# A three-layer decoder block on one core: other places in the engines' lists, value preparations in row pairs, turns of the head sums with 36 columns

## What was changed

The four transposes of a unit's head sums become four products with 36 columns of the identity, four groups of nine, so that only the nine used columns of each head come out, and VectorE reads them side by side. The value preparations are issued two steps at a time: both banks are taken first, and the products of rows 0 to 63 and of rows 64 to 127 alternate. The places of many steps on the common scale are changed, a table `MOVED` adds a shift for single batches of a kind of step, and the engines' own shifts get some other values. The amount of scores, head sums, exponentials and cross-attention is the same.

In the diff, the entries of `MOVED` that are zero are left out.

```diff
--- before.py
+++ after.py
@@ -238,9 +238,9 @@
 
 
         HEADS_AT, O_TURN = 9.2, 2.2
-        O_FULL, W_OUT, NORM1, X1T = 1.56, 1.6, 2.19, 0.87
-        EVERY, C_EXP, C_SUM, C_PT, C_OUT = 2.9, 1.43, 2.0, 3.9, 5.3
-        LAST_EXP, LAST_SUM, LAST_PT, LAST_OUT = 0.86, 1.3, 2.45, 3.35
+        O_FULL, W_OUT, NORM1, X1T = 1.54, 1.6, 2.19, 0.87
+        EVERY, C_EXP, C_SUM, C_PT, C_OUT = 2.9, 1.43, 2.0, 4.16, 5.3
+        LAST_EXP, LAST_SUM, LAST_PT, LAST_OUT = 0.86, 1.3, 2.45, 3.44
         NORM2 = 3.43
 
         def order():
@@ -252,43 +252,43 @@
                     c = PER_U * (u + 1) + 0.1
                     at += [(c, "heads_a", u), (c + 0.1, "heads_b", u), (c + 0.2, "o_turn", u)]
                 else:
-                    at += [(c, "heads_a", u), (c + 1.0, "heads_b", u), (c + O_TURN, "o_turn", u)]
+                    at += [(c, "heads_a", u), (c + 1.01, "heads_b", u), (c + O_TURN, "o_turn", u)]
             for b in range(B):
                 a = PER_B * (b - 1) + -0.61
                 if b == 0:
                     a = -60
                 if b <= 1:
                     at += [(a, "xT", b)]
-                    at += [(a + 1.3 + (1, 1.0)[b] * t, "qkv", T * b + t) for t in range(T)]
-                    at += [(a + (5, 5.2)[b], "v_copy", b), (a + (5.0, 5.0)[b], "qk_stats", b), (a + (7.2, 7.92)[b], "qk_norm", b),
-                           (a + (8.7, 8.61)[b], "split_a", b), (a + (10.2, 10.2)[b], "split_b", b)]
+                    at += [(a + 1.3 + (1, 0.52)[b] * t, "qkv", T * b + t) for t in range(T)]
+                    at += [(a + (5, 5.2)[b], "v_copy", b), (a + (5.0, 4.87)[b], "qk_stats", b), (a + (7.2, 8.31)[b], "qk_norm", b),
+                           (a + (8.7, 8.61)[b], "split_a", b), (a + (10.2, 10.9)[b], "split_b", b)]
                 if b == 0:
                     at += [(a + 2.4, "half_stats", 0), (a + 3.4, "half_norm", 0), (a + 5.1, "half_split", 0)]
                     at += [(a + 9, "bound_in", 0), (a + 10.4, "bound", 0), (a + 11, "turn", 0), (a + 11.2, "turn", 1),
                            (a + 11.4, "guard", 0)]
-                    at += [(1.5 * j - 5.9, "turn", j) for j in range(2, HP)]
+                    at += [(1.5 * j - 5.48, "turn", j) for j in range(2, HP)]
                 elif b == 1:
-                    at += [(a + 12.0, "bound_in", b), (a + 14.2, "bound", b), (PER_B * b - 0.1, "guard", b)]
+                    at += [(a + 12.0, "bound_in", b), (a + 15.99, "bound", b), (PER_B * b - 0.1, "guard", b)]
                 else:
                     a = PER_B * (b - 1)
-                    at += [(a - 7.3, "xT", b)]
+                    at += [(a - 7.42, "xT", b)]
                     at += [(a - 6.1 + 0.94 * t, "qkv", T * b + t) for t in range(T)]
                     at += [(a - 0.86, "qk_stats", b), (a + 0.11, "qk_norm", b), (a + 4.7, "v_copy", b),
-                           (a + 1.6, "split_a", b), (a + 2.9, "split_b", b), (a + 4.4, "bound_in", b),
+                           (a + 1.6, "split_a", b), (a + 2.91, "split_b", b), (a + 4.4, "bound_in", b),
                            (a + 6.3, "bound", b), (PER_B * b - 0.1, "guard", b)]
                 a = PER_B * b + PER_B - PER_U + HEADS_AT + O_TURN + O_FULL
                 if b == B - 1:
                     a = PER_B * b + PER_B + 4.57
                     for half in range(2):
-                        c = a + 1.0 * half
-                        at += [(c, "o_full_half", half), (c + 0.88, "w_out_half", half), (c + 3.6, "norm1_half", half),
-                               (c + 4.42, "x1T_half", half)]
-                    first, every, steps = a + 5.1, 1.0, (0.65, LAST_EXP, LAST_SUM, LAST_PT, LAST_PT + 0.1, LAST_OUT)
+                        c = a + 0.21 * half
+                        at += [(c, "o_full_half", half), (c + 1.55, "w_out_half", half), (c + 3.6, "norm1_half", half),
+                               (c + 5.02, "x1T_half", half)]
+                    first, every, steps = a + 5.1, 1.0, (0.31, LAST_EXP, LAST_SUM, LAST_PT, LAST_PT + 0.1, LAST_OUT)
                 else:
                     at += [(a, "o_full", b), (a + W_OUT, "w_out", b), (a + W_OUT + NORM1, "norm1", b),
                            (a + W_OUT + NORM1 + X1T, "x1T", b)]
-                    first, every = a + W_OUT + NORM1 + X1T + 1.4, (EVERY, 1.9)[b == B - 2]
-                    steps = (0.62, C_EXP, C_SUM, C_PT, C_PT + 0.1, C_OUT)
+                    first, every = a + W_OUT + NORM1 + X1T + 1.4, (EVERY, 1.83)[b == B - 2]
+                    steps = (0.54, C_EXP, C_SUM, C_PT, C_PT + 0.1, C_OUT)
                 for t in range(T):
                     n, c = T * b + t, first + every * t
                     at += [(c, "cross", 2 * n), (c + steps[0], "cross", 2 * n + 1), (c + steps[1], "cross_exp", n),
@@ -296,24 +296,27 @@
                            (c + steps[4], "pT", 2 * n + 1), (c + steps[5], "cross_out", n)]
                 c = first + every * (T - 1) + steps[5]
                 if b == B - 1:
-                    at += [(c - every + 0.05, "stats2_most", b), (c - every + 1.1, "norm2_most", b)]
-                at += [(c + 0.01, "stats2", b), (c + (NORM2, 1.4)[b == B - 2], "norm2", b)]
-            at += [(-54.9 + 0.1 * n if n < 2 else -54 + 0.25 * n if n < PREP_ACT else 0.7 + 1.55 * (n - PREP_ACT),
+                    at += [(c - every + 0.04, "stats2_most", b), (c - every + 1.1, "norm2_most", b)]
+                at += [(c + 0.01, "stats2", b), (c + (NORM2, 1.08)[b == B - 2], "norm2", b)]
+            at += [(-54.9 + 0.1 * n if n < 2 else -54 + 0.25 * n if n < PREP_ACT else 0.7 + 2.61 * ((n - PREP_ACT) // 2) + 0.1 * (n % 2),
                     "prep", n) for n in range(PREP)]
             for n in range(FPREP):
-                at += [(PER_B * (B - 1) + 0.7 + 4.23 * n, "fw_quant", n), (PER_B * (B - 1) + 3.05 + 4.23 * n, "fwT", n)]
+                at += [(PER_B * (B - 1) + 0.7 + 3.99 * n, "fw_quant", n), (PER_B * (B - 1) + 3.05 + 3.99 * n, "fwT", n)]
             return at
 
-        AT = order()
+        OF_A_BATCH = {"mask": HP, "heads_a": G, "heads_b": G, "o_turn": G, "cross": 2 * T, "pT": 2 * T, "qkv": T,
+                      "cross_exp": T, "cross_sum": T, "cross_out": T}
+        MOVED = {
+            ("heads_a", 0): -0.46, ("o_turn", 0): 0.38, ("w_out", 1): -0.04, ("x1T", 0): -0.52, ("cross", 0): -0.38,
+            ("cross", 1): 0.09, ("cross_sum", 2): 0.33, ("cross_sum", 3): -0.01, ("pT", 0): 0.33, ("pT", 2): -0.24,
+            ("stats2", 1): 0.37, ("norm2", 1): -0.19, ("norm2", 2): 0.1, ("norm2", 3): 0.72, ("xT", 3): -0.34,
+            ("qkv", 1): 0.29, ("qk_norm", 1): -0.4, ("split_a", 1): 0.32, ("split_b", 1): 0.7, ("bound_in", 2): -0.35,
+            ...
+        }
+        AT = [(c + MOVED.get((kind, n // OF_A_BATCH.get(kind, 1)), 0), kind, n) for c, kind, n in order()]
 
         def order_of(shifts):
 
             moved = sorted((c + (shifts.get(kind, 0) if c > -20 else 0), kind, n) for c, kind, n in AT)
             return [(kind, n) for _, kind, n in moved]
 
-        DVE_SHIFTS = {"o_turn": 0.21, "w_out": -0.21, "cross_out": -0.11, "norm2": -0.34, "qkv": 0.19, "qk_stats": -0.07, "qk_norm": -0.14, "split_b": -0.29}
-        ACT_SHIFTS = {"xT": 0.17, "qkv": -0.19, "qk_norm": -0.55, "split_a": -0.51}
-        POOL_SHIFTS = {"mask": -0.39, "cross_sum": 0.11, "stats2": 0.28, "qk_stats": -0.06}
+        DVE_SHIFTS = {"o_turn": 0.21, "w_out": -0.21, "cross_out": -0.11, "norm2": -0.34, "qkv": 0.19, "qk_stats": -0.07, "qk_norm": -0.14, "split_b": -0.29, "bound_in": 0.13}
+        ACT_SHIFTS = {"x1T": -0.02, "pT": -0.05, "xT": 0.23, "qkv": -0.19, "qk_norm": -0.55, "split_a": -0.51}
+        POOL_SHIFTS = {"mask": -0.39, "cross_sum": 0.11, "stats2": 0.28, "qk_stats": -0.3}
         ORDER = order_of({})
 
 
@@ -874,7 +877,7 @@
 
                 b, g = divmod(u, G)
                 dve.wait_ge(oT_psum, u + 1)
-                heads = bank("o_turn", u).rearrange("p (t j c) -> p t j c", t=T, j=G)
+                heads = bank("o_turn", u)[:, 0:T * G * (HD + 1)].rearrange("p (t j c) -> p t j c", t=T, j=G)
                 if u >= 1:
                     dve.wait_ge(o_normed, u)
                 after(v.reciprocal(rden[:, :, :], heads[:, :, :, HD]))
@@ -1276,6 +1279,28 @@
                                          start=(kt == 0), stop=(kt == T - 1))
                 return last
 
+            def values_out(n):
+
+                b, odd = divmod(n - 18, 2)
+                if odd:
+                    return
+                works = [take("prep", n), take("prep", n + 1)]
+                for c in range(4):
+                    for a in range(2):
+                        last = pe.matmul(works[a][0:M, c * D:(c + 1) * D],
+                                         kvT[CD * a:CD * (a + 1), c, b * M:(b + 1) * M],
+                                         wo_sb[CD * a:CD * (a + 1), c, :], start=True, stop=True)
+                        if c == 3:
+                            last.then_inc(prep_psum, 1)
+
```

(22 more changed lines are left out.)

## What the kernel has to compute

```python
def reference(x, ctx, W_qkv, q_scale, k_scale, W_out, Wq, Wk, Wv, Wo, bo, clip_x, clip_down, w_gate, w_up, w_down):
    # causal self-attention: 16 heads of 8, layer-normed q and k
    q, k, v = split(x @ W_qkv, 3); q = layernorm(q, q_scale); k = layernorm(k, k_scale)
    attn = softmax(where(future, min, (q / sqrt(8)) @ k.T))
    x = layernorm(x + (attn @ v) @ W_out)
    # cross-attention: 8 heads of 64 over 77 context rows
    q, k, v = x @ Wq, ctx @ Wk, ctx @ Wv
    x = layernorm(x + softmax(q @ k.T * 64 ** -0.5) @ v @ Wo + bo)
    # gated feed-forward of width 352 with fake-quantised activations (one scale for the whole tensor) and weights
    xq = act_fake_quant(x, clip_x)
    h = act_fake_quant(silu(xq @ wq(w_gate).T) * (xq @ wq(w_up).T), clip_down)
    return layernorm(x + h @ wq(w_down).T)
```

## Baseline

| | before |
|---|---|
| median of 3 runs | 290.31 us (282.2 to 291.95) |
| profiled execution | 282.3 us, span 280.6 us |
| granted TensorE clock, mean of the span | 0.913 |
| TensorE busy (matmul) | 215.0 us, 77% |
| VectorE busy | 190.3 us, 68% |
| ScalarE busy | 166.6 us, 59% |
| GpSimd busy | 112.1 us, 40% |
| chain that ended last | TensorE 43%, VectorE 24%, ScalarE 8%, issue 5%, GpSimd 3% |

### One profiled run, no edit

How to read it: one execution, slowest core, us unless ns; L and a number is a source line. 1 busy time by engine, 2 the same in 40 slices (tenths; PEclk the granted TensorE clock), 3 DMA queues, 4 the chain that set the end, 5 groups by cost and what they waited for, 6 DMA issues and landing times.

```text
span 280.6 us, 4736 instructions
## 1 busy us (share of the span) xinstructions
PE 215.0 (77%) x1576; PEld 118.1 (42%) x1576; DVE 190.3 (68%) x570; ACT 166.6 (59%) x270; POOL 112.1 (40%) x165
## 2 busy tenths in 40 slices
PE   0698897798798998798998769889979776737330
PEld 0356573343143555434355534455645652313220
DVE  0289669914875576898564896767268956895993
ACT  2167468669777875838777645667412450965325
POOL 7040027725344433654534533336222434440552
PEclk9999999889599999779999996999999999995755
DMA  3900013499389000049200000000000000000013
GB/s 118 258 1 0 4 45 94 117 205 194 91 142 161 0 2 1 2 82 169 53 0 2 2 1 2 0 0 2 0 5 0 0 2 0 0 0 0 1 37 112
DMA packets 37476, 13.38 MB, mean 48 GB/s; under 512 B 25875, under 2 KB 37067, under 8 KB 37451
## 3 DMA queue, kind: packets, MB, share of 16 engines
q1 hardware_dynamic: 36696, 12.51, 21.1%
q10 hardware_dynamic: 755, 0.55, 0.6%
HBM read 4.45 MB, written 2.31 MB: 24 GB/s over the span
## 4 chain that ended last, share of the span: by engine, by line
PE 43%; DVE 24%; ACT 8%; issue 5%; POOL 3%; ACTq 0%; DVEq 0%
PE avb L1273 12%; PE banks L1218 6%; PE ring L1262 5%; PE banks L1432 5%; PE banks L1414 5%; DVE hmaxs L1103 3%; ACT PT L572 3%; PE avb L1332 2%; PE banks L1361 2%; DVE QK L1111 2%; DVE stat L751 2%; DVE X L757 1%; ACT X L714 1%; PE banks L1383 1%; DVE mv L745 1%
## 5 line engine op out<-in xcount | busy, mean ns | idle before, releaser
L572 ACT ACTIVATE PT<-ring 128x1024 f32<-128x1024 f32 x64 | 64.7, 1024 | 25.0 <-PE ring L1262 24.8
L465 POOL TENSOR_SCALAR_AFFINE_SELECT PT<-PT 128x256 f32<-128x256 f32 (+1 forms) x96 | 49.4, 546 | 75.0 <-ACT PT L575 75.0
L1273 PE MATMUL avb<-PT,v_aug 128*32 128x128 f32 (+3 forms) x512 | 45.9, 481 | 0.5 <-POOL PT L465 0.5
L1262 PE MATMUL ring<-QK 51*128 51x512 bf16 (+3 forms) x256 | 36.4, 320 | 6.1 <-ACT PT L572 4.2
L1262 PEld LDWEIGHTS ring<-QK 51*128 51x128 bf16 x256 | 11.4, 95 | 37.3 <-issue 23.2
L1273 PEld LDWEIGHTS avb<-PT,v_aug 128*32 128x32 f32 x512 | 14.0, 114 | 18.9 <-issue 15.0
L964 DVE TENSOR_REDUCE smax<-banks 128x4 f32<-128x308 f32 x28 | 13.1, 469 | 12.5 <-PE banks L1414 12.4
L1414 PE MATMUL banks<-A,late 128*128 128x308 f32 x56 | 19.9, 451 | 1.1 <-DVE s L969 0.4
L575 ACT ACTIVATE PT<-ring 128x512 f32<-128x512 f32 x32 | 19.1, 598 | 0.3
L504 POOL TENSOR_TENSOR s<-s,srec 128x616 f32<-128x616 f32 x12 | 14.6, 1218 | 10.9 <-DVE srec L1040 10.9
L1432 PE MATMUL banks<-VO,late 128*128 128x128 f32 (+1 forms) x120 | 17.7, 298 | 0.7 <-ACT late L669 0.7
(11 more groups left out here) (202 smaller groups left out, 434.6 us busy)
## 6 DMA issues: line engine op xcount, KB each, us to landing
X<-in_x_dram SPq DMA_DIRECT2D x4, 256.0 KB, 7.1
VO<-vo_d SPq DMA_DIRECT2D x4, 256.0 KB
out_dram<-X SPq DMA_DIRECT2D x3, 256.0 KB, 2.3
vo_d<-late SPq DMA_DIRECT2D x2, 308.0 KB
vo_d<-s SPq DMA_DIRECT2D x2, 308.0 KB
QK<-NS SPq DMA_TRANSPOSE x24, 3.4
wk_sb<-in_L_xattn_Wk_dram SPq DMA_DIRECT2D x1, 256.0 KB, 7.8
wv_sb<-in_L_xattn_Wv_dram SPq DMA_DIRECT2D x1, 256.0 KB, 8.7
```

The source lines that it names most:

```text
L465: last = pool.affine_select(out=v, in_=v, pattern=[[0, v.shape[1]], [1, P]], compare_op=ALU.is_ge, fill=0.0, base=0, channel_multiplier=-1)
L572: nc.scalar.activation(PT[:, s % NPT, 1024 * r:1024 * r + w], ring[:, n % 2, 0:w], ACT.Exp).then_inc(probs_ready, 1)
L1262: last = pe.matmul(ring[:, n % 2, 512 * a + col:512 * a + col + S - kt * P], QK[at, b % 2, 1, j, kt * P:(kt + 1) * P], QK[at, b % 2, 0, j, ...
L1273: last = pe.matmul(avb[32 * j:32 * j + 32, kt * P:S], v_aug[:, b % 2, kt, h * VW:h * VW + 32], PT[:, (2 * u + j // 2) % NPT, col:col + S - ...
```

## A guess before measuring

TensorE was taken as the engine the others wait for while attention runs. Turns +1.5 us, value preparations -2 us and places -2 us made about -2.5 us, from 290.3 us to a forecast 287 us, range 277.5 to 292 us.

## Timing with the edit

Change in run time: +1.6%.

| | before | after |
|---|---|---|
| median of 5 runs | 284.64 us (282.2 to 291.95) | 287.93 us (286.04 to 290.28) |
| profiled execution, its span | 282.3 us, 280.6 us | 286.04 us, 284.3 us |
| TensorE records | 1576 | 1639 |
| TensorE busy | 215.0 us | 215.1 us |
| weight loads | 118.1 us | 121.3 us |

The changed kernel took 1.0158 of the time before, with a 95% interval of 1.010 to 1.022: about 4.5 us slower. All ratios and mean times of this document leave out the executions that were over 1.5% above the fastest one of the same kernel. 287 us was forecast, inside a range that holds the measured time, but as a gain of some 2.5 us, and the kernel lost.

What follows compares the result with a forecast made beforehand.

Steps and rivals of the forecast that it cites:

- row pairs: Value preparations, first attention batch: interleaved row halves free up to 3.9 us of TensorE, half counted for bank waits, -2 us.
- The turn: Head sums' turn in attention: four transposes become eight records, taken as 0.75 us, +0.1 us each, +1.5 us for 16.
- two bounds: Length of one turn's eight records: about 0.47 us if streaming sets the pace, up to 1.08 us if the load does.
- The upper bound: Length of one turn in attention if weight loads set the pace: up to 1.08 us.
- strongest way to the other side: Attention: load-bound turns, 0.42 us more each, 6.7 us, plus bank waits, end near 297 us; slower by over 2%: 0.15.
- new places: Shifted steps, mostly small shifts; the last batch brings its two halves closer and frees some wait, -2 us.
- sum of -2.5 us: Whole kernel: turns +1.5 us, value preparations -2 us, places -2 us; a gain under 1%, within 2% at chance 0.54.
- term of -2 us: Places of steps: the last batch's two halves come closer and free some wait, taken as -2 us.
- term of +1.5 us: Turns of head sums in attention: +0.1 us each for 16 on the chain, +1.5 us.

## Afterwards

### Why the prediction was wrong

The main cause: a turn of a unit's head sums became longer, 1.08 us instead of 0.66 us, because four transposes (one TensorE record each) became four ordinary float32 products (two records each, every one with a weight load of 128 columns). Sixteen turns of 0.42 us more are 6.7 us. With the turns alone put back to transposes the changed kernel went from 1.0158 to 0.9965 of the time before, 4.7 us by the mean times. With the new turns alone added to a kernel that had the row pairs, it went from 0.9914 to 1.0078, from 282.0 to 286.7 us. In the chain of waits about ten turns' worth of the 16 stand, and ten times 0.42 us is 4.2 us. That the length costs, and not the few columns, is shown in the old order of steps: there, with the row pairs, turns of eight records took 1.0078 with 36 columns and 1.0111 with 128. In the new order it is not settled, as said below.

- *The turn was put at 0.75 us, 0.1 us more than before; it took 1.08 us.* This is the step that failed. The prediction saw the doubling of the records and named two bounds: 0.47 us if the streamed columns set the pace, 1.08 us if the weight loads do. It took a value between them, and no row stood behind that. The upper bound came: records stay about 0.11 us apart with 36 streamed columns, eight loads take 0.97 us with 36 and also with 128, and the whole turn grew from 1.08 to only 1.16 us with all 128. TensorE's timeline of the kernel before has a row that already pointed there, one float32 product with 128 weight columns and two streamed ones:

```profile
234.79 0.38 PE L1442 MATMUL banks<-tiny,ones 1*128 1x2 f32 x2 [0.79 <-DVE tiny L1084]
```

The first of its two records lasts 0.27 us, so they are 0.11 us apart even with two columns. The Trainium skill states, in "TensorE: Matmul & The Clock Gate", section "LDWEIGHTS (loading the stationary operand)", that a load lasts about its weights' columns divided by 1.2 in nanoseconds; for 128 columns that makes an estimate of 107 ns. In the trace the spacing agrees: the seven steps between eight loads of 0.97 us, less one load's 0.19 us, are 0.111 us each; a single load's own record lasts longer, 0.19 us. That the load itself sets the pace is argued from these figures; no run changed the columns of the weights.

- *Every one of the 16 turns was counted as standing on the chain.* About ten turns' worth do: of 6.7 us, 4.7 to 4.8 us arrived by the mean times. The prediction's strongest way to the other side, turns bound by their loads, was the one that came, without the bank waits that it added.
- *The row pairs were to give 2 us, as half of the TensorE time that they free; alone they gave 2.4 us* (0.9914 of the time before, interval 0.9865 to 0.9962). The size held; the way to it is not shown. In the profiled execution with the row pairs alone the first turn starts 0.9 us earlier than before, and 0.15 us of that is left at the last turn, so where the mean gain arises stays open. Sixteen records of a pair on opposite row halves took 1.04 to 1.10 us, where 0.12 us a record made it about 2.1 us. The Trainium skill states in "TensorEngine Tiling (Array Packing)", section "Key Properties", that different tiles can load and multiply in parallel; the 0.05 us between the records of a pair agree.
- *The new places were to give 2 us; alone they gave nothing that shows* (1.0033, interval 0.9979 to 1.0088, and 2 us would be 0.993). The gain was assumed for the last batch with no row behind it, and the part of the run from the start of the last turn to the feed-forward kept its length to 0.1 us (29.46 us before, 29.55 us after).
- *287 us was forecast, and the median came to 287.93 us.* That nearness is luck. The forecast started from 290.3 us, where five executions of the kernel before have a median of 284.64 us, and its change had the wrong sign. Its own sum of -2.5 us makes 287.8 us, not 287.

So a term of -2 us was missing, and a term of +1.5 us was more than three times as large. The sum of the measured parts, -0.9% for the row pairs, +0.3% for the places and some +1.7% for the turns (4.8 of 282 us), is +1.1%, near the measured 1.6% and just inside its interval.

One result does not follow from length alone. The changed kernel with 128 instead of 36 columns in each record, its turns longer still, came to 0.9999 of the time before. Its mean granted clock was 0.940 where the changed kernel had 0.910, and a lower clock went with a longer time: the kernel before took about 282.5 us at a clock of 0.913 and 291.6 us at 0.877 or 0.878. In two executions at a clock of 0.912 the kernel with the 128-column turns took 289.12 and 289.18 us, no less than the changed kernel's mean of 288.3 us; two are too few to decide it. In the old order of steps the same turns with 128 columns had a clock of 0.918 and took 1.0111. So few columns were no cost of their own there; whether in the new order they hold the clock down, and why the chip granted more clock in that one combination, is not settled.

### What to carry to other kernels

Before transposes are replaced by products to save columns, count the records and their weight loads: here a float32 product with 128 weight columns made two loads about 0.11 us apart, and a turn with 36 instead of 128 streamed columns saved only 0.08 of 1.16 us. Float32 products on opposite halves of the array's rows, issued alternately, took about half the time here (1.04 to 1.10 us for 16 records, against about 2.1 us). A term of a sum whose two bounds lie far apart is best decided by a row with as few streamed columns: the product with two of them, its records 0.11 us apart, already showed the pace.

### What was not expected of the hardware

The granted clock differs between executions of one and the same kernel, and the time differs with it by more than the change made. The kernel before took 282.35 to 282.69 us in four executions at a mean clock of 0.913, and 290.6 to 292.0 us in four at 0.877 or 0.878: about 9 us for 0.035 of clock, on one chip. The changed kernel's five executions are less orderly: 287.47 us at 0.899, 290.28 us at 0.906, 286.04 us at 0.920. The page of the kernel before shows such falls in the middle of dense work, down to half of the clock in one slice of attention, with TensorE eight to nine tenths busy in the slices beside it. At some 2.6 us for each 0.01, an estimate from these eight, the 0.030 of clock that the 128-column turns had more in the changed kernel would be worth about 8 us, and their longer turns cost at most 0.08 us x 16 = 1.3 us; 3.8 us were measured between 288.3 and 284.5 us, so the direction agrees and the size only in part. The profiled execution of that kernel was its longest, 289.18 us at a mean clock of 0.912. Its page shows the dips of the clock in attention in other slices than those of the changed kernel:

```profile
PEclk9999999689999999989999995999999999895555
```

Two kernels that differ by a per cent have to be compared over several executions, with their clocks beside them.
